# Where GpSimd issues the table gathers among the split products of layer 0

**Profiler page.** One profiled execution on the slowest core, in us unless ns is written; L12 is line 12 of the kernel. 1 busy time (PEld: TensorE's weight loads), 2 busy tenths in 40 slices (PEclk: granted clock), 3 DMA queues, 4 the chain that ended last, 5 costly groups with the idle time before them and its releaser, 6 DMA issues.

```text
span 2554.5 us, 27836 instructions
## 1 busy us (share of the span) xinstructions
PE 2469.9 (97%) x7904; PEld 1481.6 (58%) x7904; DVE 2215.2 (87%) x1891; ACT 1101.2 (43%) x1284; POOL 1737.8 (68%) x1257
## 2 busy tenths in 40 slices
PE   1998999999999999999999999999999999999999
PEld 0455566666666666666666666666666666666643
DVE  1788799999999999999999999999999999999940
ACT  0343444444444444444444444444444444444422
POOL 7566777777767776786777678777777778545210
PEclk9999999999999999999999999999999999999999
DMA  7857477778766877887677788776777788667320
GB/s 209 243 156 245 157 224 201 204 206 237 215 208 197 238 202 185 231 222 213 195 231 211 186 219 220 223 209 215 213 208 206 199 226 232 206 190 223 115 50 0
DMA packets 300162, 509.11 MB, mean 199 GB/s; under 512 B 31293, under 2 KB 66994, under 8 KB 300128
## 3 DMA queue, kind: packets, MB, share of 16 engines
q1 hardware_dynamic: 279200, 501.60, 67.6%
q0 software_dynamic: 20928, 7.12, 2.7%
HBM read 484.88 MB, written 32.06 MB: 202 GB/s over the span
## 4 chain that ended last, share of the span: by engine, by line
PE 88%; POOL 2%; DVE 2%; issue 2%; DMA 1%; ACT 1%; SPq 1%; DVEq 0%; POOLq 0%; ACTq 0%
PE z L941 44%; PE z L904 13%; PE z L903 13%; PE z L908 13%; PE z L964 2%; POOL emb L478 1%; PE z L1070 1%; DVE p_lo L787 1%; DVE prod L780 1%; DMA xroll<-x_transposed 1%; POOL sprod L511 1%; POOL p_lo L518 1%; PE z L1058 0%; PE z L1060 0%; PE tp L897 0%
## 5 line engine op out<-in xcount | busy, mean ns | idle before, releaser
L941 PE MATMUL z<-prod,w 128*128 128x512 f32 x2816 | 1304.4, 593 | 0.0
L639 ACT ACTIVATE p_hi<-sprod 128x1024 fp32r<-128x1024 f32 x576 | 588.4, 1022 | 875.5 <-DVE sprod L780 862.9
L903 PE MATMUL z<-p_hi,w_hi 128*128 128x512 f32 (+1 forms) x1536 | 859.7, 560 | 10.5 <-ACT p_hi L639 10.5
L780 DVE TENSOR_TENSOR prod<-z,xbc 128x1024 f32<-128x1024 f32 x704 | 849.8, 1215 | 0.0
L787 DVE TENSOR_TENSOR p_lo<-sprod,p_hi 128x1024 fp32r<-128x1024 f32 x576 | 705.6, 1225 | 125.8 <-ACT p_hi L639 123.6
L941 PEld LDWEIGHTS z<-prod,w 128*128 128x128 f32 x2816 | 533.6, 189 | 447.3 <-issue 397.0
L780 DVE TENSOR_TENSOR sprod<-z,xbc 128x1024 f32<-128x1024 f32 x576 | 709.8, 1232 | 55.4 <-ACT z L606 37.1
L518 POOL TENSOR_TENSOR p_lo<-sprod,p_hi 120x1024 fp32r<-120x1024 f32 x186 | 443.7, 2385 | 433.6 <-ACT p_hi L623 432.6
L478 POOL DMA_INDIRECT emb<-tbl,idx x624 | 594.6, 953 | 189.8 <-issue 171.9
L904 PE MATMUL z<-p_hi,w_lo 128*128 128x512 f32 (+1 forms) x1536 | 610.3, 397 | 0.0
L908 PE MATMUL z<-p_lo,w_hi 128*128 128x512 f32 (+1 forms) x1536 | 512.0, 394 | 11.8 <-POOL p_lo L518 11.0
(11 more groups left out here) (71 smaller groups left out, 375.0 us busy)
## 6 DMA issues: line engine op xcount, KB each, us to landing
xbc<-x_transposed SPq DMA_DIRECT2D x192, 768.0 KB, 10.8
xbc<-x_transposed SPq DMA_DIRECT2D x192, 512.0 KB, 10.9
xroll<-x_transposed SPq DMA_DIRECT2D x186, 512.0 KB, 10.8
xbc<-x_transposed SPq DMA_DIRECT2D x64, 1024.0 KB, 8.7
x_transposed<-xT SPq DMA_DIRECT2D x64, 312.0 KB
xbc<-x_transposed SPq DMA_DIRECT2D x64, 256.0 KB, 11.5
xroll<-x_transposed SPq DMA_DIRECT2D x62, 256.0 KB, 12.8
x<-x_transposed SPq DMA_DIRECT2D x186, 80.0 KB
```

Of the source, the lines that this page charges most:

```text
L639: nc.scalar.activation(p_hi[:, u.buf, :, :], sprod[:, :, :], ACT.Copy).then_inc(hi_ready, 1)
L780: nc.vector.tensor_tensor(out[:, 0:n, :], xk[:, :].unsqueeze(1).to_broadcast([P, n, COLS]), xbc[:, b, c:c + n, :], ALU.mult).then_inc(read ...
L903: nc.tensor.matmul(out, w_hi, hi, start=start, stop=False)
L941: last = nc.tensor.matmul(z[:, :], w[n][:, u.chunk + j - SPLIT_CHUNKS[n], :], prod[:, u.buf, j, :], start=begin and j == 0, stop=end and j ...
```

**Old kernel.**

| what | value |
|---|---|
| time, median of 3 | 2556.18 us (2555.35 to 2557.75) |
| the profiled execution | 2556.21 us, its span 2554.5 us |
| busy: TensorE / VectorE / ScalarE / GpSimd | 2469.9 / 2215.2 / 1101.2 / 1737.8 us |
| TensorE waited for the first gathered rows | 54.0 us, once |
| TensorE waited for GpSimd's `p_lo` (L518) | 11.0 us, 2 times, longest 9.1 us |
| TensorE waited for ScalarE's `p_hi` (L639) | 10.5 us, 6 times, longest 4.6 us |
| gathers (L478) on GpSimd | 624, 594.6 us, mean 953 ns |

**Computes.**

```python
e = jnp.stack([tbl_0[ids[:, 0]], ..., tbl_38[ids[:, 38]]], axis=1)
for idx, (W, b) in enumerate(params):          # three layers, 128 outputs each
    z = jnp.einsum('bhd,bkd,hks->bsd', x0, xk, W) + b[None, :, None]
    z = jax.nn.relu(z)
    if idx != n_layers - 1:
        xk = z[:, :half, :]
        direct.append(z[:, half:, :])
    else:
        direct.append(z)
logit = jnp.sum(jnp.concatenate(direct, axis=1), axis=-1)
h = jnp.concatenate([z, dense_ctx], axis=1)
h = jnp.maximum(h @ W_top1 + b_top1, 0.0)
h = jnp.maximum(h @ W_top2 + b_top2, 0.0)
y = h @ W_top3
```

**Modification.** In GpSimd's layer 0 the callback that issues gathers stood at one place, ahead of the second subtraction. It is now called at three places, ahead of each of the three subtractions, with a third of the tile's share each time (16 gathers: 5, 5, 6; 12 gathers: 4, 4, 4). For block 1, 30 gathers instead of 26 stand ahead of the first tile of the loop, and the last 9 all stand ahead of the first subtraction; before, 8 stood ahead of the second subtraction and 5 behind the tile. The gathers behind the tile `t == turn(i)` stay.

```diff
                 multiply(sprod0, 0, sprod0_ready)
+                if before_low:
+                    before_low(0)
                 subtract_high(0)
                 pool.wait_ge(lo0_ready, S0 * g + 1)
                 multiply(sprod0, 1, sprod0_ready)
                 if before_low:
-                    before_low()
+                    before_low(1)
                 subtract_high(1)
                 pool.wait_ge(l0_used, N0 * g)
                 multiply(prod0, 3, prod0_ready)
                 pool.wait_ge(lo0_ready, S0 * g + 2)
                 multiply(sprod0, 2, sprod0_ready)
+                if before_low:
+                    before_low(2)
                 if between:
                     between()
                 subtract_high(2)
...
-                    def fetch_rows():
-                        gather(range(sum(shares[:t]), sum(shares[:t + 1])))
+                    def fetch_rows(part=None):
+                        first, n = sum(shares[:t]), shares[t]
+                        if part is not None:
+                            first, n = first + part * n // S0, (part + 1) * n // S0 - part * n // S0
+                        gather(range(first, first + n))
...
                         filler = fetch_rows if fetch and t > turn(i) else None
                         if t == 0 and not before:
-                            filler = lambda: gather(range(BLOCK1[0], BLOCK1[1]))
+                            filler = lambda part: gather(range(BLOCK1, FIELDS) if part == 0 else ())
                         layer0(i, t + 2, filler, sums)
-                    if t == 0 and not before:
-                        gather(range(BLOCK1[1], FIELDS))
                     if fetch and t == turn(i):
                         fetch_rows()
 
-            BLOCK1 = (26, 34)
+            BLOCK1 = 30
...
-            gather(range(BLOCK1[0]))
+            gather(range(BLOCK1))
```

**Outcome.** About level: a run takes 0.39% less time than it did.

| what | before | after |
|---|---|---|
| time, median | 2556.11 us (2553.97 to 2557.75, 6 runs) | 2545.99 us (2544.30 to 2547.75, 6 runs) |
| the profiled execution's span | 2554.5 us | 2544.0 us |
| TensorE busy | 2469.9 us | 2465.3 us |

The ratio is 0.9961, with a 95% interval of 0.9949 to 0.9974: 10.1 us faster.

The account below looks back on a forecast made before the run. TensorE was taken to bound the long middle, so gains lay before 302 us: 9.05 + 2 + 5.2 = 16 us, less a new wait of 0 to 6 us; likeliest gain 11 us, 2545 us, range 2535 to 2553.

Parts of the forecast that it names:

- Nothing from the steady blocks: Long middle, 400 to 1000 us: TensorE is busy throughout at full clock, GpSimd only has to be in time; no gain expected.
- The slower kernel that was feared: Steady blocks: gathers make a first or third remainder 0.3 us late over some 40 tiles; 2567 us at 0.5 us; slower 0.06.
- The waits of 9.05 and 2 us for the second remainder go: Before 302 us: TensorE's 9.05 us wait at 261.12 us and a 2 us one a tile earlier go, as 6 gathers move.
- A new wait of 0 to 6 us for the third remainder: Same tile as the 9.05 us wait: third remainder ends near 265.5 us, TensorE asks at about 259; 0 to 6 us lost.
- 2.3 + 2.9 us of clock if it stays up: Around the two waits: granted clock 0.95 over 45 us and 0.93 over 42 us, worth 2.3 and 2.9 us if kept up.
- Block 1's placing is worth under 1 us, since no wait of TensorE stands behind GpSimd's idle time: Block 1's gathers fill time in which GpSimd waited for ScalarE, with no TensorE wait behind it: gain under 1 us.

**Why the prediction was right in its sum and wrong in three of its terms.**

The measured outcome: 10.1 us faster, forecast 11. The main cause is that, in tiles 4 and 5 (counted over the blocks from 0, four to a block), 6 of the 16 gathers no longer stand ahead of GpSimd's second remainder and of the two products behind it. With the gathers of the later blocks in thirds and block 1's left as before, the kernel was 7.1 us faster than before (ratio 0.9973, 0.9961 to 0.9984); with the change but the 16 gathers split 0, 10, 6 in place of 5, 5, 6 it was still 8.4 us faster. The second cause is block 1's placing: alone it took 4.4 us. By these medians the 6 gathers are worth 4.0 to 5.4 us of the 10.1 (an estimate: 10.1 - 4.4 - 1.7 and 7.1 - 1.7, where 1.7 = 10.1 - 8.4 is the filling of idle time ahead of the first remainder). Each gain in time carries some 3 us to either side, so the shares are rough. The traces say the same where they are steady. TensorE's step from the first plain layer-0 matmul of tile 3 to that of tile 4 took 41.3 us before and 38.0 with the change, and 37.0 to 38.0 in every kernel with the split 5, 5, 6.

- **Nothing from the steady blocks.** Right. From 400 to 2300 us TensorE is busy for all 1900 us at full clock with the change too. Counted from one early matmul of the same trace (tile 1's first plain layer-0 matmul, at 88.97 us before and 88.39 after), the kernel is 9.1 us ahead after tile 5 and 9.2 us ahead near 2370 us. The slower kernel that was feared, with a late remainder in some 40 steady tiles, did not come: TensorE's one wait for a remainder ends at 262.15 us. (Its price of 2567 us was summed too high: 0.5 us in 40 tiles on top of 2545 is 2565.)
- **The waits of 9.05 and 2 us for the second remainder go.** Right. Both are gone; the second remainder of tile 5 ends at 237.92 us, before anyone asks. The prediction left open whether a pause of 7.74 us between two gathers would stay ahead of it; it did not.
- **A new wait of 0 to 6 us for the third remainder.** Right in kind, too small in size: 7.99 us. GpSimd's third remainder ended at 262.10 us, 3.4 us sooner than the 265.5 forecast. TensorE asked at 254.16 (262.15 - 7.99), where 259 had been forecast (270.68 - 11 is 259.7), because it had gained 8.0 us before that step and not only the 2 of the earlier wait. So the 9.05 us wait was all but replaced, and tile 5's step became only 1.0 us shorter. What was gained earlier ran into GpSimd: between its first product of tile 4 (178.01 us) and the last remainder of tile 5 it waits for no other engine, and its one long idle stretch is the pause, now 8.61 us. A gain in front of the pause need not come out behind it. In all seven kernels of this study it ended between 252.3 and 254.9 us, though the gather ahead of it ended anywhere from 243.9 to 250.4. With the last six gathers moved behind the third remainder that wait went, but tile 6's first product was now late, ScalarE stood 8.23 us for it and TensorE 4.38 us, and the kernel took 2543.4 us, 12.4 us less than before. So the bound is one of GpSimd and not of one remainder; whether of its work or of the end of its pause, no run tells.
- **2.3 + 2.9 us of clock if it stays up.** Wrong twice. The clock did not stay up: the stretch at half clock that went with the 9.05 us wait goes with the 7.99 us wait as well (the granted clock was 0.95 and 0.93 in the two stretches from 215 and 260 us before, 0.97 and 0.91 after). And part of it had been counted already, with the wait. Busy time of the kernel before by 4 us, the last three columns being granted clock, DMA share and GB/s:

```profile
252.00:256.00 4.00, 0.07 (x1) 0.00 (x0) 1.13 (x2) 0.00 (x0) 1.70 (x2) 0.92 0.57 209
256.00:260.00 4.00, 0.00 (x0) 0.00 (x0) 0.00 (x0) 0.00 (x0) 3.37 (x4) 0.50 0.08 6
260.00:264.00 4.00, 2.88 (x7) 2.30 (x8) 0.00 (x0) 0.00 (x0) 4.00 (x3) 0.50 0.15 54
264.00:268.00 4.00, 3.93 (x11) 1.80 (x9) 1.32 (x2) 1.97 (x2) 3.92 (x4) 0.80 0.42 144
```

TensorE stood from 252.07 to 261.12 us. So all of the first stretch's 2.3 us, and 0.6 us of the second's 2.9, fell into time in which it had nothing to do; a clock that stayed up could give back 2.2 us at most, and not 5.2.
- **Block 1's placing is worth under 1 us, since no wait of TensorE stands behind GpSimd's idle time.** This is the step that failed in its reasoning. The rows of TensorE waiting for GpSimd show none there, but the dependency ran through a third engine: ScalarE rounds GpSimd's products and VectorE's in one fixed order, and stood 4.75 and 3.03 us for a GpSimd product, so that roundings of TensorE's main chain came late, by 0.81 and 0.85 us as the rows say and by 1.4 us each from start to start. With the change tile 2's step is 3.2 us shorter, and 2.7 to 3.2 us in all four kernels that have this placing and nothing in its stead. Made alone, it took 4.4 us (2.3 to 7.2), though its one trace, the slowest of its ten runs, kept 2.2 us. With the change but GpSimd kept busy for 7.8 and 5.8 us where the gathers had been, ScalarE's waits were back at 4.23 and 2.63 us and 2.3 of the 3.2 us at tile 2 were lost. In time that kernel was 8.3 us faster than before, which cannot be told from the change's 10.1.

On that last point the Trainium skill, "PSUM — Partial Sum Buffer", section "Engine vs sequencer instructions", says: "ScalarE/VectorE/GpSimdE queues are strict FIFO." The trace agrees: ScalarE stood 4.75 us for one product of GpSimd's, until 132.49 us, and a product of VectorE's that had been ready since 130.27 us was rounded only behind it, at 133.46.

The sum came out right by luck, as two errors cancelled. Of the 11 us forecast, some 9 were to come from tile 5's wait and the clock around it; tile 5's step gave 1.0. The steps of tiles 2, 3 and 4 were to give the other 2 and gave 3.2 + 1.6 + 3.2 = 8.0 us in the trace. The 1.6 us of tile 3's step are not shown to be the change's: a half-clock stretch is missing there (the clock was 0.89 and 0.69 in two slices of 4 us from 184 us before and is 1.00 after, which is 0.11 x 4 + 0.31 x 4 = 1.7 us), but with block 1's gathers left as before it is missing as well, where the program is still the one of before, and among four traces of one and the same program up to there the gain over before by tile 3 was 0.5 to 4.8 us.

**What to carry to other kernels.**

When work of an engine that is off the critical path is moved, follow each of its products through every in-order engine that touches it: a row "A waited for B" names only the last link, and a wait of ScalarE for GpSimd can be a wait of TensorE under another name. When a wait and the low clock around it are both to be won, count of the clock only what falls outside the wait. Where the helping engine waits for nobody over a stretch, a better order inside it shortens a wait until the next consumer finds it late; there count its work and its pauses over the whole stretch and see when TensorE, once it is earlier, will ask again. A landmark that recurs once per tile, counted from an early one of the same trace, shows in which step a gain arises. But one trace is one execution: here kernels that were the same program up to a landmark differed there by up to 0.5 us at tile 2 and by 4.3 us at tile 3. Compare traces of kernels that share the part in question before a step's gain is believed.

**What the runs showed of the hardware.**

GpSimd paused once per execution between two gathers, for 3.9 to 8.6 us, with nothing in the profile to wait for. In all seven kernels it was ahead of the program's 114th gather, behind different instructions, and it ended between 252.3 and 254.9 us. With the change it ended as the DMA engines ran out of work. Busy time by 4 us, the last three columns being granted clock, DMA share and GB/s:

```profile
240.00:244.00 4.00, 4.00 (x16) 2.60 (x15) 3.96 (x4) 2.50 (x3) 3.42 (x3) 1.00 1.08 385
244.00:248.00 4.00, 4.00 (x15) 2.62 (x14) 3.97 (x4) 1.44 (x2) 0.00 (x0) 1.00 0.96 274
248.00:252.00 4.00, 4.00 (x15) 2.64 (x14) 3.96 (x5) 1.03 (x2) 0.00 (x0) 1.00 0.30 114
252.00:256.00 4.00, 2.16 (x6) 0.77 (x5) 3.21 (x3) 0.00 (x0) 2.83 (x3) 1.00 0.06 8
```

GpSimd is idle in the second and third slice, while the transfers go from full to nearly none. That the gather waited for earlier ones to land fits this and the count; no run took the pause away, so its cause stays open. So does what each microsecond of it costs: it was 8.61 us long with the change and 3.91 us with the last six gathers moved behind the third remainder.

A wait of 4.38 us went with half clock: behind it, with the last six gathers moved, matmuls of 512 columns started 0.43 us apart, where at full clock they start 0.23 us apart. The Trainium skill, "TensorE: Matmul & The Clock Gate", section "What's actually happening", knows two levels, 1.2 and 2.4 GHz. By an estimate from these, 512 columns take 0.427 and 0.213 us; the trace has 0.43 and 0.23, so the half-clock spacing agrees and the one at full clock is 8% longer. The length of a wait alone did not decide whether the clock fell. At one and the same place, behind the rounding that TensorE waits for in tile 3's step, waits of 1.93, 2.49 and 2.98 us went with a lower clock (0.89 and 0.69, 0.59 and 0.98, 0.55 and 0.59 in the two slices of 4 us from 184 us), and with waits of 1.63, 1.74 and 2.82 us it stayed at 1.00. The stretch at half clock lasted about as long with a wait of 7.99 us as with one of 9.05: over the four slices of 4 us from 252 to 268 us the clock was 0.92, 0.50, 0.50 and 0.80 before and 1.00, 0.68, 0.50 and 0.54 after, which is 5.1 us of clock both times.
